# Single copies of the turned probabilities, and attention ahead of the inner stage on ScalarE

### What does this kernel compute?

```python
# L0: attention, 16 heads of 32 channels
x = x * s1[:, None, :]
x = (x - mu) * jax.lax.rsqrt(var + EPS_IN)
q = heads(jnp.einsum('bsh,oh->bso', x, q_weight) * q_dc[:, None, :])
k = heads(jnp.einsum('bsh,oh->bso', x, k_weight) * k_dc[:, None, :])
v_flat = jnp.einsum('bsh,oh->bso', x, v_weight) * v_dc[:, None, :] * s2[:, None, :]
attn = jax.nn.softmax(jnp.einsum('bhqd,bhkd->bhqk', q, k) * scale, axis=-1)
out = jnp.einsum('bhqk,bhkd->bhqd', attn, v)
out = jnp.einsum('bsh,oh->bso', out, w_weight) * w_dc[:, None, :]
skip = jnp.einsum('bsh,oh->bso', v_flat, u_weight) * u_dc[:, None, :]
x = x_in + out + skip
# L1: inner stage, scan over tokens, gate
xr, gate = jnp.split(x @ W_in.T, 2, axis=-1)
xc = silu(causal_conv_of_4_taps(xr + t_emb) + b_conv)
xn = (xc - mu) / jnp.sqrt(var + 1e-05) * ln_g + ln_b
Bm, Cm, dt = jnp.split(xn @ W_xproj.T, 3, axis=-1)
h = jnp.clip(h * ad[:, :, None] + bd[:, :, None] * xt[:, None, :], -10.0, 10.0)   # each token
yt = jnp.einsum('bd,bdh->bh', ct, h)
x = x + ((y + D * xn) * silu(gate)) @ W_out.T
```

### What does the change do?

On VectorE and ScalarE the copies of the turned probabilities are made one by one: parts 2 and 3 in slot 11, parts 0 and 1 in slot 12, where before each engine made both of its copies in slot 12. On ScalarE the attention's operations of a slot come ahead of the inner stage's. In the early iterations the fourth part of the softmax moves from slot 9 to slot 7 on ScalarE (from 10 to 9 on VectorE and GpSimd), and the copy of `v`, before in slot 8, stands between the third and the fourth part. On TensorE the transposes of the normalised x move from the end of slot 15, behind the `w` products, to the end of slot 14, ahead of them.

```diff
--- before.py
+++ after.py
@@ -357,8 +357,9 @@
                     nc.gpsimd.tensor_tensor(rstd[:, 1:2], rstd[:, 0:1], half_n[:], ALU.pow).then_inc(s_rs, 1)
 
             def attention(s, n):
-                if s in (6, 7, 8, 10):
-                    nm = (6, 7, 8, 10).index(s)
+                at = (6, 7, 8, 9) if early(n + L_ATT) else (6, 7, 8, 10)
+                if s in at:
+                    nm = at.index(s)
                     j = SOFTMAX[nm]
                     pool.wait_ge(s_ri, n * 4 + nm + 1)
                     nc.gpsimd.tensor_tensor(
@@ -451,6 +452,11 @@
                 act.wait_ge(*filled(name, n))
                 nc.scalar.activation(dst, src, ACT.Copy).then_inc(free[BANK[name]], 1)
 
+            def v_copy(n):
+                if n:
+                    act.wait_ge(*filled("pv", n - 1))
+                kept("v", n, v_tok[:], bank["pa"][:])
+
             def attention(s, n):
                 if s == 0:
                     if n:
@@ -458,13 +464,12 @@
                     kept("xnT", n, flat(xn_t[:]), bank["ps1"][:])
                 if s == 3:
                     kept("k", n, flat(k_t[:]), bank["pi"][:])
-                if s == (8 if early(n + L_ATT) else 7):
-                    if n:
-                        act.wait_ge(*filled("pv", n - 1))
-                    kept("v", n, v_tok[:], bank["pa"][:])
-                if s in (5, 6, 7, 9):
-                    nm = (5, 6, 7, 9).index(s)
+                if s == 7 and not early(n + L_ATT):
+                    v_copy(n)
+                for nm in {5: (0,), 6: (1,), 7: (2, 3)}.get(s, ()) if early(n + L_ATT) else {5: (0,), 6: (1,), 7: (2,), 9: (3,)}.get(s, ()):
                     j = SOFTMAX[nm]
+                    if nm == 3 and early(n + L_ATT):
+                        v_copy(n)
                     act.wait_ge(s_mx, n * 4 + nm + 1)
                     if n:
                         act.wait_ge(*filled(f"p{j}", n - 1))
@@ -473,9 +478,9 @@
                         last = nc.scalar.activation(prob[:, j, m, :], chunks(bank[f"ps{j}"][:])[:, m, :], ACT.Exp,
                                                     bias=nmax[:, col:col + 1], accum_out=rsum[:, col:col + 1])
                     last.then_inc(free[f"ps{j}"], 1)
-                if s == 12:
-                    for j in (3, 1):
-                        kept(f"p{j}", n, flat(prob_t[:, j]), bank[f"ps{j}"][:])
+                if s in (11, 12):
+                    j = 3 if s == 11 else 1
+                    kept(f"p{j}", n, flat(prob_t[:, j]), bank[f"ps{j}"][:])
 
             def inner(s, m):
                 if s == 3:
@@ -544,10 +549,10 @@
                         output(s, i - L_OUT)
                     if active(i, L_SCAN):
                         gates(s, i - L_SCAN)
+                    if active(i, L_ATT):
+                        attention(s, i - L_ATT)
                     if active(i, L_INN):
                         inner(s, i - L_INN)
-                    if active(i, L_ATT):
-                        attention(s, i - L_ATT)
 
         @block.vector
         def _(dve):
@@ -661,8 +666,9 @@
                         dve.wait_ge(*filled(f"s{j}", n))
                         nc.vector.tensor_reduce(nmax[:, 4 * j:4 * j + 4], chunks(bank[f"ps{j}"][:]), AX.X, ALU.max,
                                                 negate=True).then_inc(s_mx, 1)
-                if s in (6, 7, 8, 10):
-                    j = SOFTMAX[(6, 7, 8, 10).index(s)]
+                at = (6, 7, 8, 9) if early(n + L_ATT) else (6, 7, 8, 10)
+                if s in at:
+                    j = SOFTMAX[at.index(s)]
                     dve.wait_ge(*emptied(f"s{j}", n))
                     nc.vector.reciprocal(rinv[:, 4 * j:4 * j + 4], rsum[:, 4 * j:4 * j + 4]).then_inc(s_ri, 1)
                 if s == 9:
@@ -675,10 +681,10 @@
                             out=x1_t[:, m, :], in0=chunks(bank["pi"][:])[:, m, :], scalar=table[:, n, UF + m:UF + m + 1],
                             in1=chunks(s1_res[:])[:, m, :], op0=ALU.mult, op1=ALU.add)
                     last.then_inc(free["pi"], 1)
-                if s == 12:
-                    for j in (2, 0):
-                        dve.wait_ge(*filled(f"p{j}", n))
-                        nc.vector.tensor_copy(flat(prob_t[:, j]), bank[f"ps{j}"][:]).then_inc(free[f"ps{j}"], 1)
+                if s in (11, 12):
+                    j = 2 if s == 11 else 0
+                    dve.wait_ge(*filled(f"p{j}", n))
+                    nc.vector.tensor_copy(flat(prob_t[:, j]), bank[f"ps{j}"][:]).then_inc(free[f"ps{j}"], 1)
                 if s == 13:
                     scaled("pv", n, o_t[:], VF)
 
@@ -886,7 +892,7 @@
                     by_channel("w", n, w5[:, 3], 0, o_t)
 
             def layer_norm(s, n):
-                if s == 15:
+                if s == 14:
                     pe.wait_ge(s_xn, n + 1)
                     transposes("xnT", n, lambda j: x_tok[:, P * j:P * j + P])
 
```

### Where does the old version spend its time?

The page is one execution under the profiler, slowest core; times in us unless marked ns, Lnnn a source line. Parts: engine busy times, 40 slices in busy tenths (PEclk is TensorE's granted clock), DMA queues, the critical chain, the costliest instruction groups (busy, mean ns, idle before and its releaser), DMA issues.

```text
span 2168.6 us, 36662 instructions
## 1 busy us (share of the span) xinstructions
PE 1907.0 (88%) x13764; PEld 1314.1 (61%) x13764; DVE 1686.0 (78%) x2843; ACT 1159.3 (53%) x2416; POOL 558.9 (26%) x486
## 2 busy tenths in 40 slices
PE   5888888898999999999999999999999976776767
PEld 4877778776676666666667666666666642222222
DVE  3556565689888888889988888888888887777774
ACT  4234333465555566666666655556665655545543
POOL 1122212223322322232233333323223222122121
PEclk9999899999999999999999999999999998888887
DMA  6011011167777676777766677767767779999995
GB/s 277 21 55 35 31 31 57 33 169 194 195 195 193 182 188 180 190 198 196 193 187 191 186 195 195 192 188 187 188 179 187 196 193 243 238 229 245 235 228 130
DMA packets 128016, 369.97 MB, mean 171 GB/s; under 512 B 27216, under 2 KB 28240, under 8 KB 126944
## 3 DMA queue, kind: packets, MB, share of 16 engines
q1 hardware_dynamic: 127840, 367.63, 63.7%
HBM read 333.23 MB, written 34.34 MB: 169 GB/s over the span
## 4 chain that ended last, share of the span: by engine, by line
PE 54%; issue 19%; DVE 14%; ACT 8%; POOL 3%; DMA 2%; SPq 1%; POOLq 0%; ACTq 0%; DVEq 0%
PE pi L833 17%; PE pa L833 10%; PE pa L956 8%; DVE ring L630 5%; PE ps L826 5%; PE pa L840 5%; DVE xc L705 4%; PE py L929 4%; PE ps L910 3%; ACT xc L492 2%; ACT prob L473 2%; PE ps L858 2%; PE ps L881 1%; DVE x_t L674 1%; POOL zb L397 1%
## 5 line engine op out<-in xcount | busy, mean ns | idle before, releaser
L630 DVE CUSTOM_DVE_ANT_0 ring<-ring,xb,top 128x1024 f32<-128x1024 f32 x512 | 734.2, 1434 | 60.1 <-ACT xb L448 49.2
L448 ACT ACTIVATE xb<-xb,bq 128x1024 f32<-128x1024 f32 x512 | 586.9, 1147 | 334.3 <-DMA xb<-xn_d 306.2
L929 PE MATMUL py<-ring,c_bd 128*32 128x512 f32 x2048 | 277.4, 664 | 126.5 <-DVE ring L630 126.5
L364 POOL TENSOR_TENSOR prob<-prob,rinv 128x512 f32<-128x512 f32 x128 | 134.1, 1051 | 601.1 <-DVE rinv L667 601.1
L705 DVE SCALAR_TENSOR_TENSOR xc<-xr,cvec,xc 128x128 f32<-128x128 f32 x768 | 261.6, 407 | 0.6 <-ACT xc L492 0.5
L833 PEld LDWEIGHTS pi<-xn_t,w 128*128 128x128 f32 x2048 | 245.7, 199 | 14.5 <-issue 10.0
L833 PE MATMUL pi<-xn_t,w 128*128 128x128 f32 x2048 | 248.7, 282 | 3.3 <-DVE x_t L690 3.3
L956 PE MATMUL pa<-w_out,z_t 128*128 128x512 f32 x512 | 241.2, 618 | 0.0
L929 PEld LDWEIGHTS py<-ring,c_bd 128*32 128x32 f32 x2048 | 57.5, 116 | 269.8 <-issue 176.3
L473 ACT ACTIVATE prob<-ps,nmax 128x128 f32<-128x128 f32 x512 | 177.3, 356 | 5.9 <-DVE nmax L662 5.9
L956 PEld LDWEIGHTS pa<-w_out,z_t 128*128 128x128 f32 x512 | 96.6, 198 | 119.4 <-issue 119.4
(11 more groups left out here) (128 smaller groups left out, 2900.5 us busy)
## 6 DMA issues: line engine op xcount, KB each, us to landing
xb<-xn_d SPq DMA_DIRECT2D x512, 512.0 KB, 5.6
xn_d<-xn_tok SPq DMA_DIRECT2D x128, 128.0 KB
zb<-xn_d SPq DMA_DIRECT2D x32, 512.0 KB, 5.3
x_tok<-in_x SPq DMA_DIRECT2D x32, 256.0 KB, 2.6
s_res<-in_cond SPq DMA_DIRECT2D x32, 256.0 KB, 4.4
s_res<-in_x_t SPq DMA_DIRECT2D x32, 256.0 KB, 8.2
x_d<-thg SPq DMA_DIRECT2D x128, 64.0 KB
x_o<-x_d SPq DMA_DIRECT2D x32, 256.0 KB, 4.8
```

The source lines that it names most:

```text
L364: nc.gpsimd.tensor_tensor(prob[:, j], prob[:, j], rinv[:, 4 * j:4 * j + 4, None].to_broadcast([P, 4, T]), ALU.mult).then_inc(s_pr, 1)
L448: nc.scalar.activation(xb[buf][:], xb[buf][:], ACT.Copy, scale=bq[e % 2][:, s:s + 1]).then_inc(s_u, 1)
L630: nc.vector._custom_dve(bass.dve_ops.TENSOR_ADD_SAT, out=ring[:, entry(j, s), :], in0=ring[:, entry(j, s - 1), :], in1=xb[step % XBUF][:], ...
L929: last = nc.tensor.matmul(py[32 * col:32 * col + 32, H * half:H * half + H], c_bd[j % 2][:, s, :], ring[:, entry(j, s), H * half:H * half ...
```

### What were the times without the change?

| | |
|---|---|
| median of 3 runs | 2164.77 us (2162.27 to 2166.21) |
| the profiled execution, time and span | 2170.38 us, 2168.6 us |
| PE / DVE / ACT / POOL busy, share of the span | 88% / 78% / 53% / 26% |
| 80 to 490 us (early): PE, DVE, ACT busy of 410.00 us | 350.44, 255.44, 167.84 us; mean PEclk 0.95 |
| 490 to 1720 us (everything): of 1230.00 us | 1182.95, 1087.13, 743.56 us; mean PEclk 1.00 |
| 1720 to 2168 us (scan alone): of 448.00 us | 318.67, 317.16, 220.87 us; mean PEclk 0.85 |
| PE waiting for DVE `prob_t` L681, 700 to 1600 us | 24.9 us in 15 waits, longest 1.7 us |
| PE waiting for ACT `v_tok` L452, 120 to 500 us | 36.9 us in 8 waits, longest 4.6 us |

### What was expected?

The prediction took TensorE to bound the kernel where everything runs. It summed 11 us with a scan and 7 us in the early iterations to 18 us, giving 2147 us in a range of 2128 to 2164.

### Faster or slower?

Faster: a run takes 0.68% less time than it did.

The changed kernel takes 2153.07 us in the median of six runs (2149.07 to 2155.28), the kernel before 2168.56 us in the median of its six beside them (2162.27 to 2172.48). The ratio is 0.9932, 95% interval 0.9917 to 0.9947: faster by 0.7%, some 15 us.

The account below looks back on a forecast made before the run.

Parts of the forecast that it names:

- Single copies with a scan: Iterations with a scan: bank freed one slot earlier wins about 0.55 of TensorE's 1.66 us wait, some 21 iterations, 11 us.
- Norm ahead: Early iterations: turning the norm ahead of the w products hides TensorE's 0.75 us wait for its copy.
- The early softmax order: Early iterations: copy of v about 2 us earlier, tanh about 2 us later, u products start 0.4 us later.
- The early net: Iterations without a scan, all early effects together: about 0.8 us won in each of nine iterations, 7 us.
- The rival of the prediction: Late tanh delays VectorE's inner chain 2 us in ten early iterations; adds 20 us, about 2185 us; slower: chance 0.12.
- The rival's other half: Other iterations: the earlier bank only moves TensorE's wait to the products with v; part of the about 2185 us rival.
- The sum: Whole kernel: 18 us won, 2147 us; the stretch with the scan alone untouched.

### Why the prediction came near, and which of its steps failed

**Main cause.** The kernel became faster because the turned probabilities are copied one by one and because the norm is turned (the normalised x transposed) ahead of the w products. These two edits alone took 2138.34 us against 2167.49 us, ratio 0.9864. The softmax order of the iterations without a scan (fourth part and copy of v earlier) gives about half of it back: alone it took 2181.04 us against 2166.28 us (1.0066), and with everything else of the change but this order the kernel took 2136.49 us (0.9858), 16 us better than the whole change by the ratios. The order of stages on ScalarE moved nothing that could be measured.

**Single copies with a scan: right, a size too large.** The prediction said that of TensorE's wait of 1.66 us only 0.55 us is won, since VectorE must do the same work before its second copy, for which the products with v wait. The period, from one iteration's scores to the next, fell from 58.47 to 58.08 us, by 0.39 us: about 8 us in 20 iterations, where 11 us were expected. The term was mis-sized by the hand-over from the copy to the products. Before, the copy ended at 1021.54 us and the products started at 1022.08 us, 0.54 us later; now the copy ends at 1014.85 us and the products start at 1015.00 us, 0.15 us later, which the sum left out. With the single copies alone the period was 58.07 us, so nothing else has a part in it.

**Norm ahead: right, and larger.** The prediction set 0.75 us an early iteration for the hidden wait. With this edit alone the waits of 6.3 us in nine iterations were gone and the early period (the same distance without a scan, from the 3rd scores on) fell by 0.95 us, from 43.43 to 42.48 us; with a scan nothing changed.

**The early softmax order: the direction was seen, the price was not.** The prediction said that the wait for v would fall by 2 us and come back ahead of the u products (scaled v times the skip weight), which would start 0.4 us late. In the iterations that it compared, the u products started 15.93 us after the scores before (293.82 to 309.75 us) and 16.08 us after (292.63 to 308.71 us): 0.15 us late. But the step stopped at their start and left their length as it was. Two iterations of the kernel before, one with this order alone, one with everything but this order:

```profile
265.91 5.24 PE L833 MATMUL pi<-xn_t,w 128*128 128x128 f32 x32
309.75 3.86 PE L833 MATMUL pi<-xn_t,w 128*128 128x128 f32 x32
```

```profile
315.77 5.47 PE L839 MATMUL pi<-xn_t,w 128*128 128x128 f32 x32 [3.29 <-DVE xn_t L658]
```

```profile
337.36 3.81 PE L839 MATMUL pi<-xn_t,w 128*128 128x128 f32 x32
```

In the eight iterations of the early period the u products took 3.8 to 5.2 us by turns in the kernel before, 4.59 us in the mean; with this order alone they took 5.47 us every time. From their end to the next scores it is 22.7 us in both kernels (24.5 us in the last iteration). So the 1.0 us by which the period grew is 0.15 us of later start and 0.88 us of longer u products. Beside the other parts the same reading gives 5.36 us with the order (the whole change) and 3.85 us without it, with 21.2 us behind them in both (24.2 us in the last): 0.14 and 1.51 us, together the 1.65 us by which these periods differ (43.03 and 41.37 us).

What makes the same 32 products longer is the clock. Waits and clock of those stretches: the kernel before, then after (length, busy time and count of PE, PEld, DVE, ACT, POOL; then the granted clock, the DMA share, GB/s):

```profile
307.10:309.70 2.60, 2.56 (x12) 2.57 (x13) 1.65 (x6) 1.35 (x8) 0.00 (x0) 0.50 0.00 0
309.70:313.50 3.80, 3.80 (x35) 3.80 (x34) 3.27 (x11) 0.49 (x1) 1.06 (x1) 0.96 0.01 2
```

```profile
303.80:306.00 2.20, 1.92 (x12) 1.52 (x12) 0.00 (x0) 2.20 (x12) 0.89 (x1) 0.75 0.02 4
308.70:314.00 5.30, 5.29 (x34) 5.29 (x35) 3.53 (x12) 0.63 (x1) 0.49 (x1) 0.72 0.01 2
```

Before, the wait of 4.61 us was followed by twelve short transposes at a clock of 0.50, half speed (1.2 of 2.4 GHz), and the u products ran at 0.96 in the iteration shown. After, the transposes ran at 0.75, and the second wait was followed by the long products at 0.72. This fits what the Trainium skill says (TensorE: Matmul & The Clock Gate, Part 1): "the default state is throttled, and activity releases the throttle"; the rows agree, with 0.50 behind a wait and 1.00 in busy stretches. Not every wait brings the low clock: in the first early iteration with this order alone the u products followed a wait of 3.30 us at 1.00 and took 3.84 us. So the waits alone misjudge the price: with this order alone those for v and for the scaled v together were 1.4 us longer an iteration (21.2 + 29.6 against 38.6 us in nine), but the transposes between them ran at 1.00 instead of 0.50.

**The early net: wrong.** The prediction booked 0.8 us for each of nine early iterations, 7 us. From the 2nd to the 11th scores the profiled executions differ by 0.6 us in all; from the 3rd on by 0.4 us each. It took the early order as costing 0.4 us; alone it costs 1.0 us, and beside the other parts 1.7 us an iteration (43.03 against 41.37 us). The parts do not simply add: single copies and norm ahead give 0.43 and 0.95 us alone and 1.7 us together (41.69 us). The waits do add (5.1 and 5.8 us less alone, 10.9 us less together, from the 2nd to the 11th scores); what does not is the length of the matmuls, 1.2 us more and 2.8 us less alone, but 4.5 us less together, since with both edits the u products settle from 5.19 to 3.82 us in the course of the iterations.

**The rival of the prediction, a late tanh that delays VectorE's inner chain by 2 us in each early iteration.** In the changed kernel no wait of TensorE shows this delay: TensorE's wait ahead of the transposes of the inner activation fell from 14.7 to 9.3 us, as with the single copies alone. The chain shows once the u products no longer wait: when VectorE scales v ahead of the product with the tanh, they run at once, and TensorE waits 3.73 us further on, for a copy that stands behind the taps of the inner stage. That kernel took 2161.44 us, ratio 0.9979, worse than the whole change, and by slower matmuls and not by longer waits. The rival's other half, that the earlier bank only moves the wait to the products with v, was right in kind: 0.39 of 1.66 us were won.

**The sum.** Predicted were 18 us, measured 15 us by the ratio. That it came so near is in good part luck. Of the 15.1 us by which the profiled executions differ, only 8.1 lie where the prediction looked for its 18 (7.5 with a scan, 0.6 without); the other 7.0 lie where its sum had nothing: 1.0 us in the start, 2.3 us in the one iteration in which the scan begins and 3.7 us in the end without attention. What makes the 2.3 us was not tried; the last is within the spread of that stretch from kernel to kernel.

### What carries over to other kernels?

Before a wait is counted as a gain, follow the engine's next instructions to the next thing they need: here 1.66 us of wait was worth 0.39 us, because the second copy ended no sooner, and 2 us won for v came back as a wait of 3.3 us. Then look at what runs behind the wait and at which clock: here the long u products came to stand there and took 1.5 us more. An operation moved forward in an in-order queue pushes back all that stood there, so ask who waits for those. A change of several parts should be timed part by part: the two edits that pay gave 1.4%, and the third took half of it.

### What did the runs show of the hardware that was not expected?

The same instructions, in the same order, took 41.64 and 46.16 us in neighbouring iterations, at mean granted clocks of 0.96 and 0.85, in the kernel that scales v ahead of the product with the tanh: where TensorE's clock fell behind a wait of 3.73 us, the granted clock was 0.50 from 314.4 to 326.0 us of the iteration shown, and 1.00 from 328.2 us on. In the kernel before, three lengths take turns: 43.84, 42.47 and 43.38 us (mean clocks 0.92, 0.96 and 0.92). With the whole change it is two, 42.56 and 42.77 us; with the early softmax order alone it is one, 44.22 us. So one iteration of each kernel is not enough to compare two kernels. What decides whether the low clock ends early or late was not tried.
